# Phase 2 of a four-phase kernel rebuilt: the routing weights spread by DMA, the gated product kept in PSUM, the weights turned inside the main block

**Profile.** One profiled execution on the slowest core, in us unless ns is written; L12 is line 12 of the kernel. 1 busy time (PEld: TensorE's weight loads), 2 busy tenths in 40 slices (PEclk: granted clock), 3 DMA queues, 4 the chain that ended last, 5 costly groups with the idle time before them and its releaser, 6 DMA issues. The chain is left out here.

```text
span 1241.3 us, 21458 instructions
## 1 busy us (share of the span) xinstructions
PE 1089.0 (88%) x6397; PEld 833.1 (67%) x6399; DVE 912.5 (74%) x1833; ACT 632.8 (51%) x1151; POOL 653.8 (53%) x558
## 2 busy tenths in 40 slices
PE   4899999999985999999999999999749999993675
PEld 3677777777775777777767777778528888882332
DVE  4667676766665687777677677776648999995996
ACT  2344334434433565656666666666425555552665
POOL 4442144224304556565555555656338999886451
PEclk8899999999997999999999999999869999997555
DMA  5600000000003000000000000000090000000001
GB/s 135 166 17 18 7 13 15 7 15 14 6 1 93 1 1 1 1 1 2 1 0 0 1 1 0 0 1 1 18 118 1 1 0 1 0 0 1 17 17 34
DMA packets 55859, 22.60 MB, mean 18 GB/s; under 512 B 36204, under 2 KB 54894, under 8 KB 55790
## 3 DMA queue, kind: packets, MB, share of 16 engines
q1 hardware_dynamic: 54526, 20.98, 8.0%
q10 hardware_dynamic: 1264, 0.85, 0.3%
HBM read 19.73 MB, written 2.10 MB: 18 GB/s over the span
## 5 line engine op out<-in xcount | busy, mean ns | idle before, releaser
L974 POOL TENSOR_TENSOR hid<-hid,WB 128x512 f32<-128x512 f32 (+1 forms) x176 | 255.8, 1465 | 207.3 <-DVE hid L995 193.3
L1001 DVE TENSOR_TENSOR HL<-hid,HH 128x512 fp32r<-128x512 f32 x192 | 175.6, 915 | 99.9 <-ACT HH L947 97.6
L947 ACT CAST HH<-hid 128x512 fp32r<-128x512 f32 x192 | 119.6, 623 | 102.4 <-POOL hid L974 96.6
L636 POOL TENSOR_TENSOR QB<-QH,one 128x512 bf16<-128x512 f32 x64 | 64.9, 1041 | 189.2 <-ACT QH L594 189.0
L995 DVE TENSOR_TENSOR hid<-bank,act 128x512 f32<-128x512 f32 x192 | 131.0, 683 | 18.2 <-ACT act L935 11.1
L935 ACT ACTIVATE act<-bank 128x512 f32<-128x512 f32 x192 | 115.0, 599 | 33.7 <-PE bank L889 27.6
L1472 ACT ACTIVATE HH<-bank 128x512 fp32r<-128x512 f32 x128 | 76.8, 600 | 82.5 <-PE bank L1433 81.6
L889 PE MATMUL bank<-XH,W2H 128*128 128x512 f32 x192 | 77.6, 404 | 18.3 <-DVE hid L995 18.3
L1225 POOL TENSOR_TENSOR masked<-same,chl 128x512 fp32r<-128x512 f32 x64 | 84.0, 1314 | 17.0 <-DVE same L1216 17.0
L954 ACT COPY WB<-bank 128x512 f32<-128x512 f32 x112 | 65.5, 585 | 47.2 <-POOL hid L974 37.0
L1514 DVE SCALAR_TENSOR_TENSOR HL<-bank,HH 128x512 fp32r<-128x512 f32 x128 | 83.6, 681 | 3.7 <-ACT HH L1472 3.4
(11 more groups left out here) (257 smaller groups left out, 2811.4 us busy)
## 6 DMA issues: line engine op xcount, KB each, us to landing
X<-in_x SPq DMA_DIRECT2D x4, 512.0 KB, 9.7
st_t<-in_ctx SPq DMA_DIRECT2D x16, 128.0 KB, 2.8
st_v<-in_ctx SPq DMA_DIRECT2D x64, 32.0 KB, 2.2
nat<-in_L_ffn_W SPq DMA_DIRECT2D x4, 512.0 KB
out<-X SPq DMA_DIRECT2D x8, 256.0 KB, 2.3
cn<-in_ctx SPq DMA_DIRECT2D x2, 896.0 KB, 12.9
nat<-in_itok_BxS2xS SPq DMA_DIRECT2D x2, 896.0 KB, 14.9
nat<-in_L_ffn_W SPq DMA_DIRECT2D x1, 1024.0 KB
```

The source lines that it names most:

```text
L947: act.copy(HH[0:m, v % HD, :], hid[0:m, v % HD, :]).then_inc(s_hi, 1)
L974: pool.tensor_tensor(hid[0:m, v % HD, :], hid[0:m, v % HD, :], WB[0:m, s % 2, :], ALU.mult).then_inc(s_gated, 1)
L1001: dve.tensor_tensor(HL[0:m, v % HD, :], hid[0:m, v % HD, :], raw(HH[0:m, v % HD, :]), ALU.subtract).then_inc(s_lo, 1)
```

**Timings so far.**

| what | before |
|---|---|
| time, median of 3 runs | 1245.18 us (1245.12 to 1245.33) |
| the profiled execution: its time, its span | 1243.0 us, 1241.3 us |
| busy PE / DVE / ACT / POOL, whole span | 88% / 74% / 51% / 53% |
| from 500 to 680 us: units done | 72, which is three chunks |
| from 500 to 680 us: idle of PE before W2, W3 and spreading matmuls | 8.4 + 2.0 + 0.7 us |
| from 500 to 600 us: DVE, ACT, POOL busy; granted clock | 73.9, 61.3, 55.9 us; 1.00 |
| first and last transposes of the block that turns the weights | 381.5 and 393.1 us |

**Reference program.**

```python
x = x + _L0_xattn_ref(_layernorm(x), ctx_512, ...)       # phase 1
x = x + _L0_ffn_ref(_layernorm(x), Wg, routing_bias, W1, W2, W3, Ws1, Ws2, Ws3)   # phase 2
x = x + _L1_xattn_ref(_layernorm(x), ...)                # phase 3
x = x + _L1_ffn_ref(_layernorm(x), ...)                  # phase 4

def _L0_ffn_ref(x, Wg, routing_bias, W1, W2, W3, Ws1, Ws2, Ws3):   # E, K = 8, 4; D = 128, H = 341
    gate = jnp.einsum('bsd,ed->bse', x, Wg) + routing_bias
    _, top_idx = jax.lax.top_k(gate, K)
    mask = jax.nn.one_hot(top_idx, E, dtype=gate.dtype).sum(-2)
    weights = jax.nn.softmax(jnp.where(mask > 0, gate, -jnp.inf), axis=-1) * mask
    out = _swiglu(x, Ws1, Ws2, Ws3)                      # silu(x w1) * (x w2), then w3
    h1 = jnp.einsum('bsd,ehd->ebsh', x, W1)
    h2 = jnp.einsum('bsd,ehd->ebsh', x, W2)
    eo = jnp.einsum('ebsh,edh->ebsd', jax.nn.sigmoid(h1) * h1 * h2, W3)
    return out + jnp.einsum('ebsd,bse->bsd', eo, weights)
```

**Modification.** The function for phase 2 is written anew. The weights are turned in the same block as the main loop, in between the norm and the routing of chunk 0. The routing weights are transposed to WT (one row for each expert, the first for ones, without high and low parts); SyncE then copies row by row to WB by DMA from SBUF to SBUF, one row to up to 128 partitions, with seven slots of WB. GpSimd multiplies the silu by WB instead of the product; VectorE multiplies that into the second product in place, in its PSUM bank, and the high and low parts are read from there. The second product has three banks instead of two. The small steps of the neighbouring chunks are cut finer and put after other units.

```diff
--- before.py
+++ after.py
...
+        def glu_phase(st, items, rows, W1H, W1L, W2H, W2L, W3H, W3L, gates, load):
+            NU, NS, SLOTS, HD, LAG = NU0, ER + RU, 7, 3, 3
+            user = [[MAIN + MAIN * s + k for k in range(MAIN)] if s < ER else [E0 * MAIN + s - ER] for s in range(NS)]
+            source = {u: s for s in range(NS) for u in user[s]}
+            pieces = [[(1 + s, 0, P)] if s < ER else [(e, at, n) for e, _, n, at in REST_PIECES[s - ER]] for s in range(NS)]
+            NG = len(source)
+            FINISH = {5: "back", 6: "add", 7: "stats", 8: "scales"}
+            AHEAD = {0: "norm", 9: "normT", 11: "weights", 12: "logits", 13: "compare", 14: "ties", 15: "ranks",
+                     16: "weigh", 17: "weightsT"}
...
+            act1 = sb(st, "act1", [P, HD, CW])
+            HH, HL = (sb(st, n + "2", [P, HD, CW], f32r) for n in ("HH", "HL"))
+            WB, acc = sb(st, "WB2", [P, SLOTS, CW]), sb(st, "acc2", [P, CW])
+            U1 = Ring(bank[0:2], sem(st, "u1_full"), sem(st, "u1_free"))
+            U2 = Ring(bank[2:5], sem(st, "u2_full"), sem(st, "u2_free"))
+            EO, s_eo = (bank[5], bank[7]), sem(st, "eo_free")
+            R = Ring(bank[6:7], sem(st, "r_full2"), sem(st, "r_free2"), sem(st, "r_high2"))
+            K = Ring(bank[0:6], sem(st, "turn_full"), sem(st, "turn_free"), sem(st, "turn_high"))
+            s_wb = [sem(st, f"wb_landed{k}") for k in range(SLOTS)]
...
-                return RI * c + RI - 2 + i
+                return 4 * c + 2 + i
...
+            def steps(c, q, first, last, do):
+                def past_unit(stage, u):
                     if u >= 0:
                         do(stage, u, c, q)
                     elif not first:
                         do(stage, NU + u, c - 1, 1 - q)
...
                 for v in range(NU):
                     do("up", v, c, q)
-                    if v == 1 and first:
...
-                    past("hidden", v - TURN)
-                    past("down", v - LAG)
+                    past_unit("split", v - 1)
+                    past_unit("gate", v)
+                    past_unit("down", v - LAG)
                     if v == LAG and not first:
                         do("collect", 0, c - 1, 1 - q)
-                    if v == LAG + 2 and not first:
-                        do("back", r_item(c, 0), c - 1, 1 - q)
...
-                        for stage, step, i in gates.stages:
-                            if v == step:
-                                do(stage, r_item(c, i), c + 1, 1 - q)
+                    if v in FINISH and not first:
+                        do(FINISH[v], r_item(c, 0), c - 1, 1 - q)
+                    if v in AHEAD and not last:
+                        do(AHEAD[v], r_item(c, ITEM.get(AHEAD[v], 0)), c + 1, 1 - q)
             def run(eng, do, clear=lambda: None):
+                turns = lambda a, b: [do("turnW", n, 0, 0) for n in range(a, min(b, len(items)))]
                 do("norm", 0, 0, 0)
+                turns(0, 5)
                 do("normT", 0, 0, 0)
...
+                turns(5, 7)
+                do("weights", 1, 0, 0)
+                turns(7, 10)
+                do("logits", 1, 0, 0)
+                for stage in ("compare", "ties", "ranks", "weigh"):
+                    do(stage, 0, 0, 0)
+                do("weightsT", 2, 0, 0)
+                turns(10, len(items))
+                steps(0, 0, True, False, do)
...
             with nc.Block() as block:
+                @block.sync
+                def _(sp):
+                    load(sp)
+                    def spread(c, q):
+                        sp.wait_ge(gates.s_wt, c + 1)
+                        sp.sem_inc(s_begun, 1)
+                        for s in range(NS):
+                            if s >= SLOTS:
+                                sp.wait_ge(s_gated, gated(c, user[s - SLOTS][-1]))
+                            elif not (isinstance(c, int) and c == 0):
+                                sp.wait_ge(s_gated, gated(c - 1, user[s + SLOTS][-1]))
+                            for e, at, n in pieces[s]:
+                                sp.dma_start(WB[at:at + n, s % SLOTS, :],
+                                             gates.WT[q][e:e + 1, :].rearrange("e (a w) -> e a w", a=1).to_broadcast([1, n, CW])).then_inc(s_wb[s % SLOTS], 16)
+                    spread(0, 0)
+                    with sp.Fori(0, CHUNKS // 2 - 1) as i:
+                        spread(i * 2 + 1, 1)
+                        spread(i * 2 + 2, 0)
+                    spread(CHUNKS - 1, 1)
...
                                 R.wait_read(pe, x_item(c))
-                            for i, (hi, lo) in enumerate(up(v)):
-                                U = (U1, U2)[i]
+                                if isinstance(c, int) and c == 0:
+                                    K.wait_read(pe, len(items) - 1)
+                            for U, hi, lo in ((U1, W1H, W1L), (U2, W2H, W2L)):
                                 U.wait_free(pe, n)
-                                for m, (w, x_) in enumerate(((hi, XH), (lo, XH), (hi, XL))):
-                                    ins = pe.matmul(U.bank(v)[0:rows(v), :], w, x_[q][:, :], start=(m == 0), stop=(m == 2))
-                                ins.then_inc(U.full, 1)
+                                to = U.bank(v)[0:rows(v), :]
+                                pe.matmul(to, hi[:, v, 0:rows(v)], XH[q][:, :], start=True, stop=False)
+                                pe.matmul(to, lo[:, v, 0:rows(v)], XH[q][:, :], start=False, stop=False)
+                                pe.matmul(to, hi[:, v, 0:rows(v)], XL[q][:, :], start=False, stop=True).then_inc(U.full, 1)
                         elif stage == "down":
-                            pe.wait_ge(s_lo, n + 1)
+                            U2.wait_read(pe, n)
...
-                        elif stage == "spread":
-                            gates.ready(pe, R, v, c)
-                            WBK.wait_free(pe, c * NS + v)
-                            w, x_ = gates.product(v)
-                            pe.matmul(WBK.bank(0)[:, :], w, x_, start=True, stop=True).then_inc(WBK.full, 1)
...
-                        elif stage != "stats":
-                            gates.on_tensor(pe, stage, R, v, c, XH[q], XL[q])
+                        elif stage == "weights":
...
+                        elif stage == "weightsT":
+                            pe.wait_ge(gates.s_wtok, c + 1)
+                            R.wait_free(pe, v)
...
                         n = c * NU + v
                         if stage == "up":
                             m = rows(v)
-                            if glu:
-                                U2.wait_free(act, n)
-                                U1.wait_full(act, n)
-                                act.activation(act1[0:m, v % 2, :], U1.bank(v)[0:m, :], ACT.Silu).then_inc(U1.free, 1)
-                            else:
-                                wait_count(act, s_lo, n + 1 - HD)
-                                U1.wait_full(act, n)
-                                act.activation(hid[0:m, v % HD, :], U1.bank(v)[0:m, :], ACT.Relu).then_inc(U1.free, 1)
-                        elif stage == "hidden":
+                            past(s_hid, act, n + 1 - HD)
+                            U1.wait_full(act, n)
+                            act.activation(act1[0:m, v % HD, :], U1.bank(v)[0:m, :], ACT.Silu).then_inc(U1.free, 1)
+                        elif stage == "split":
                             m = rows(v)
-                            wait_count(act, s_down, n + 1 - HD)
-                            if weighted[v] is None:
-                                U2.wait_read(act, n)
-                            else:
-                                act.wait_ge(s_gated, gated(c, v))
-                            act.copy(HH[0:m, v % HD, :], hid[0:m, v % HD, :]).then_inc(s_hi, 1)
-                        elif stage == "spread":
-                            if v >= 2:
-                                act.wait_ge(s_gated, gated(c, user[v - 2][-1]))
-                            elif not (isinstance(c, int) and c == 0):
-                                act.wait_ge(s_gated, gated(c - 1, user[NS + v - 2][-1]))
-                            WBK.wait_full(act, c * NS + v)
-                            act.copy(WB[:, v % 2, :], WBK.bank(0)[:, :]).then_inc(WBK.free, 1)
+                            past(s_down, act, n + 1 - HD)
+                            act.wait_ge(s_hid, n + 1)
+                            act.copy(HH[0:m, v % HD, :], U2.bank(v)[0:m, :]).then_inc(s_hi, 1)
                         elif stage == "collect":
...
+                        elif stage == "compare":
+                            act.wait_ge(gates.s_sub, c + 1)
+                            act.activation(gates.ex[:, :, :], gates.ex[:, :, :], ACT.Exp).then_inc(gates.s_exp, 1)
+                        elif stage == "weightsT":
+                            past(s_gated, act, NG * (c - 1))
```

(208 more changed lines are left out.)

161 lines of the change are left out of this document (15 added, 146 removed).

**Predicted.** TensorE was taken to bound phase 2, with VectorE's loop close to it. A chunk at 56.3 us saves 3.7 us, about 30 for eight, and the start 6: 1245 - 30 - 6 = 1209 us, between 1193 and 1225 us.

**After the run.** Slower: a run takes 30.3% more time than it did.

The changed kernel takes 1623.69 us (median of 4 runs, 1622.83 to 1623.87) where the kernel before took 1245.26 us in the same comparison: 1.303 times as long, with an interval of 1.301 to 1.306. The span of the profiled execution is 1620.9 us, 379.6 us more than before. From the first W1 matmul of chunk 0 to that of the last unit it is 839.3 us (406.3 to 1245.6), where it was 477.1 us (404.8 to 881.9): 362.2 of the 379.6 us. Those 191 units are 7.96 chunks, so a chunk takes 105.5 us instead of 59.9 us.

What follows compares the result with a forecast made beforehand.

Steps and rivals of the forecast that it cites:

- the price of a spread: Phase 2: a 256 KB DMA from one partition, set against a store's 2.3 us; the sum has no term for it.
- The other side: Phase 2: at 4.9 us each, 14 DMAs take 68 us a chunk, about 1303 us in all; chance of slower 0.06.
- What TensorE gains: Phase 2: 14 spreading matmuls off TensorE save 3.3 us a chunk, less idle time up to 3.7 us.
- TensorE's own floor: Phase 2: by TensorE alone a chunk would fall to 60 - 3.3 - 3.7 = 53.0 us.
- VectorE's loop: Phase 2: multiplication, high part, low part and two handovers take 2.19 us a unit, 52.5 us for 24 units.
- The start: Before chunk 0's main loop: overlapping the turning of the weights with the routing saves 6 us.

**Why the prediction was wrong.**

**The main cause.** The routing weights of an expert stand in one SBUF partition, and the DMA that spreads them reads that partition 128 times. Partitions 0 to 3 share one path for DMA reads, here called a port: four DMA engines that read them got 26 GB/s in sum, and in the changed kernel nearly all 16 engines together got 29 GB/s, where one alone got 24. A chunk spreads 14 x 256 KB, 3.67 MB; at the 35 GB/s that the trace shows on average from 500 to 700 us that is 105 us, and a chunk took 105.5 us, where it took 59.9 us before. With each packet read from its own partition, of a tile of constants, and nothing else changed, the kernel took 1195.7 us instead of 1623.69 us. With every spread reading four partitions of such a tile, a step of 4 instead of 1 between them made 1195.86 us out of 1909.23 us.

**The step that failed: the price of a spread.** The forecast of 1209 us gave the transfers no term. Its only measured price was the 2.3 us of a store of 256 KB of the output, by which 14 spreads take 32 us and hide in a chunk put at 56.3 us. That store reads 128 partitions; the spread reads one. The place that the bytes are read from was not priced by any row: a spread lands after 19.1 us, and one follows the other every 7.5 us (105.5 / 14), so two or three are under way at a time. The transfers thus set the length of the chunk, not TensorE. With the packets read from 128 partitions a spread did land in 2.3 us, so the row was right for what it showed.

**The other side was named, but at a guess.** The prediction named the spread by DMA, read from one partition, as the strongest way to a slower kernel, at 4.9 us a spread and 1303 us in all, with a chance of 0.06 for any slower outcome. That was the mechanism that came, priced too low: with the measured 7.5 us the same sum gives about 1600 us. No row stood behind the 4.9 us (it is half of the 9.7 us that the page before has for a load of 512 KB, another kind of transfer), and the kernel before had no DMA that reads one SBUF partition. An unpriced transfer of 29 MB in the inner loop was reason for a far larger chance.

**What TensorE gains: right, and under-sized.** With the port out of the way the rebuilt phase does what was forecast, and more: 49 us less when each packet reads its own partition of a tile of constants, 45 us when the weights are laid into sixteen copies in other partitions and everything is computed, where 36 us were forecast. With own partitions a chunk takes 54.3 us (432.1 us from the first unit to the last, over 7.96 chunks); the forecast was 56.3 us, and 53.0 us as TensorE's own floor. The line of the first W1 matmul in that run:

```profile
L958 PE MATMUL bank<-XH,W1H x192: 392/396/481, 406.6 to 838.7; 128*128 128x512 f32 x184, 128*125 128x512 f32 x8
```

From the third unit to the last it is 41 us less than before, where about 30 were forecast for the eight chunks, and the start gives 2.4 us, where 6 were. That the time of this run lies in the predicted range is so in part luck, since the two misses go opposite ways.

**VectorE's loop: no bound, by little.** The prediction feared a new bound: VectorE's multiplication, ScalarE's high part and VectorE's low part follow one another in every unit, and this loop was put at 2.19 us. The timeline of the kernel that reads own partitions shows it:

```profile
561.99 0.70 DVE L1079 TENSOR_TENSOR bank<-bank,act 128x512 f32<-128x512 f32 x1
...
562.78 0.59 ACT L1021 CAST HH<-bank 128x512 fp32r<-128x512 f32 x1 [0.28 <-DVE bank L1079]
...
563.10 0.40 PE L958 MATMUL bank<-XH,W1H 128*128 128x512 f32 x1
...
563.40 0.69 DVE L1083 TENSOR_TENSOR HL<-bank,HH 128x512 fp32r<-128x512 f32 x1 [0.71 <-ACT HH L1021]
...
564.00 0.69 DVE L1079 TENSOR_TENSOR bank<-bank,act 128x512 f32<-128x512 f32 x1
...
565.20 0.40 PE L958 MATMUL bank<-XH,W1H 128*128 128x512 f32 x1
```

From one multiplication to the next it is 2.01 us, and from one unit's first matmul to the next 2.10 us, which is nine matmuls at 0.23 us. The handovers take less than 0.1 us each (0.1 us each had been assumed), so the loop stays just shorter than TensorE's own work. From 500 to 700 us TensorE waits 6.3 us for the routing weights of the next chunk and 1.2 us for VectorE to free a bank, where it waited 11.1 us in 180 before.

**The start: 2.4 us instead of 6.** Turning the weights alongside the routing was to save 6 us. The third unit begins at 409.44 us with own partitions, against 411.84 us before, where it came after the stall for the first spread. TensorE waits 5.58 us for the routing weights before it turns the rest. This term had no part in the miss.

**The clock** was 0.80 of full speed between 500 and 700 us of the changed kernel and 1.00 before; it was 1.00 again with own partitions. It fell with TensorE's waiting. It didn't set the time: in that stretch TensorE was idle for 65.0 of 200 us before the W2 matmuls, even at that clock, as the waits of the changed kernel show (who waited for what, us in total, times, longest):

```profile
PE bank L956 <- DVE HL L1081: 65.0, 15, 10.3
```

**What to carry to other kernels.**

Before a row is spread over partitions by DMA, ask how many source partitions the packets are read from, not only how many bytes move and where they go: a price taken from a transfer over 128 partitions says nothing for one over a single partition. If the rate hardly changes with the number of busy DMA engines, look for a limit that they share; here copies of the source in partitions 4 apart (0, 4, 8, 12) removed it, and four partitions 2 or 32 apart gave only about twice the rate of four neighbours (53 and 49 GB/s against 26). Sixteen copies, 8 partitions apart and made by transposes that ran anyway, turned 1623.69 us into 1199.75 us here.

**What the runs showed of the hardware.**

- One DMA engine draws nearly as much from a row in SBUF as 16 do: 24 GB/s at a busy share of 0.06, 29 GB/s at 0.95. Reading partitions 0, 4, 8 and 12, each busy engine moved about 24 GB/s (68 GB/s at a share of 0.18). A high share of busy DMA engines in the changed kernel means that they wait.
- By the partitions read, with the same bytes and four engines: 0 to 3 gave 26 GB/s; 0, 2, 4 and 6 gave 53; 0, 32, 64 and 96 gave 49; 0, 4, 8 and 12 gave the 68 that the kernel asks for, so their limit is at least that.
- Reading one source many times cost nothing by itself at this rate: four source partitions at distances of 4, each read 32 times a transfer, gave the same time (1195.86 us) as 128 partitions read once (1195.7 us).
- GpSimd's multiplication took 1292 ns in the kernel with own partitions, beside VectorE operations that read PSUM, and 1465 ns in the kernel before, where VectorE's low part reads two tiles in SBUF; the cause wasn't tried.
